# Bias add in two halves by PSUM bank, row tile 1's scores three matmul slots behind row tile 0's beside value products, whole-step turn buffers

### What is the reference?

```python
xn = layernorm(x, ln1_g, ln1_b)
qkv = xn.reshape(B, H * W, C) @ qkv_w + qkv_b          # H = W = 48, C = 768, 12 heads of 64
attn = jnp.einsum('bqc,bkc->bqk', q * scale, k)         # 2304 queries x 2304 keys a head
attn = attn + rel_h[..., :, None] + rel_w[..., None, :]
attn = jax.nn.softmax(attn, axis=-1)
out = jnp.einsum('bqk,bkc->bqc', attn, v)
x = shortcut + out @ proj_w + proj_b
return x + gelu(layernorm(x) @ mlp_w1 + mlp_b1) @ mlp_w2 + mlp_b2
```

### What does the change do?

The bias add of 768 keys becomes two adds of 384 keys, one a PSUM bank, with six partial minima and one small reduction every third step. The scores of row tile 0 are issued beside value products of row tile 1, then the other way round, each with its own semaphore pair. The two turned key tiles of a step fill one buffer, with one high copy and one subtraction for both, in alternate buffers. A value product comes two steps after its turn, not one. The output is copied in two parts at step 3, and each fold has its own spare columns, its own copy and its own step (5, 6, 7). The lines that TensorE's part loses are those of `scores`, `fold` and `step` above.

```diff
-        pT_hi = [n_.sb(f"pT_hi{i}", [P, CH], F32R) for i in range(6)]
-        pT_lo = [n_.sb(f"pT_lo{i}", [P, CH], F32R) for i in range(6)]
-        low = [n_.sb(f"low{i}", [P, 3]) for i in range(6)]
+        pT_hi = [n_.sb(f"pT_hi{i}", [P, 2, CH], F32R) for i in range(3)]
+        pT_lo = [n_.sb(f"pT_lo{i}", [P, 2, CH], F32R) for i in range(3)]
+        low = [n_.sb(f"low{i}", [P, 6]) for i in range(6)]
+        lowest = [n_.sb(f"lowest{i}", [P, 1]) for i in range(6)]
...
-        fold_ps = turn_ps[1][:, :, WIDE:2 * WIDE].rearrange("p r (t d) -> p r t d", d=HD)
-        turned_half = [turn_ps[i][:, :, 0:WIDE].rearrange("p r (t i) -> p r t i", i=HD) for i in range(2)]
         row_tiles = [slice(0, HD), slice(HD, P)]
 
-        def in_token_order(tile):
-
-            return tile.rearrange("p (t r i) -> p r t i", r=2, i=HD)
+        def turn_banks(g, s):
+            return turn_ps[(g + s + 1) % 2]
...
+                def score(g, p, s, r, i):
+                    qt, c = s // 3, s % 3
+                    rows, at = row_tiles[r], slice(qt * P, (qt + 1) * P)
+                    key = (g // NCH % 2) * TOK + (i // 2) * (TOK // 2) + c * CH
+                    if i == 0:
+                        wait(pe, added[r], 9 * g + s)
+                    last = pe.matmul(score_ps[:, r, 0:CH], qg[p][rows, i % 2, at], keys[rows, key:key + CH],
+                                     start=(i == 0), stop=(i == 2))
+                    if i == 2:
+                        last.then_inc(scored[r], 1)
+
+                def value(product, r, j):
+                    g2, p2, u = product
+                    rows, kt = row_tiles[r], 2 * u + j // 2
+                    part = (pT_hi, pT_lo)[j % 2][u % 3]
+                    last = pe.matmul(out_ps[:, r, 0:CH].rearrange("p (a c) -> p a c", a=2), values[rows, kt, :],
+                                     part[rows, :, j // 2 * WIDE:(j // 2 + 1) * WIDE],
+                                     start=(kt == 0 and j == 0), stop=(kt == TT - 1 and j == 3))
+                    if r == 1 and j == 3:
+                        last.then_inc(multiplied, 1)
+
+                def fold(g, p, s):
+                    t = s - 5
+                    pe.wait_ge(oT_done, 2 * (g - 1))
                     for a in range(2):
                         for r, rows in enumerate(row_tiles):
+                            last = pe.matmul(turn_banks(g, s)[:, r, CH:CH + HD], oT[p][rows, a, t * P:(t + 1) * P],
+                                             con["fold"][rows, :], start=(a == 0), stop=(a == 1))
+                    last.then_inc(folded, 1)
+
+                def turns(g, s, turn):
+                    g2, p2, u = turn
+                    for kt in (2 * u, 2 * u + 1):
+                        for t in range(3):
+                            for r, rows in enumerate(row_tiles):
+                                at = kt % 2 * WIDE + t * HD
+                                last = pe.transpose(turn_banks(g, s)[:, r, at:at + HD],
+                                                    probs[3 * p2 + t][rows, kt * P:(kt + 1) * P], con["ident"][rows, rows])
+                    last.then_inc(turned, 1)
 
                 def step(g, p, s):
+                    turn, product, more = earlier(g, p, s, 11), earlier(g, p, s, 13), not none(g)
+                    folds = s in (5, 6, 7) and not none(g - 2)
+                    if turn or folds:
+                        wait(pe, lo_done, min(9 * g + s - 12, 9 * GROUPS))
+                    if folds:
+                        if not turn:
+                            wait(pe, halved, 3 * (g - 2) + s - 6)
+                        fold(g, p, s)
+                    if turn:
+                        if turn[2] % 3 == 0:
+                            pe.wait_ge(exped, 9 * turn[0] + 6 + turn[2] // 3 + 1)
+                        turns(g, s, turn)
+                    if s == 0 and more:
                         pe.wait_ge(q_in[p], 32 * (g // 2) + 32)
                         wait(pe, k_in, 64 * (g // NCH))
+                        if g == 0:
+                            pe.wait_ge(front["k_first"], 64)
+                    if product:
+                        if product[2] % 3 == 0:
+                            pe.wait_ge(v_in[product[2] // 3], 16 * (product[0] // NCH) + 16)
+                    if product and product[2] and more:
+                        pe.wait_ge(lo_done, 9 * product[0] + product[2] + 1)
+                        for i in range(3):
+                            score(g, p, s, 0, i)
+                            value(product, 1, i)
+                        for i in range(3):
+                            value(product, 0, i)
+                            score(g, p, s, 1, i)
+                        for r in range(2):
+                            value(product, r, 3)
+                    else:
+                        if more:
+                            for i in range(3):
+                                for r in range(2):
+                                    score(g, p, s, r, i)
                         if product:
+                            wait(pe, oT_done, 2 * product[0])
+                            pe.wait_ge(lo_done, 9 * product[0] + product[2] + 1)
+                            for j in range(4):
+                                for r in range(2):
+                                    value(product, r, j)
...
                         v.wait_ge(biased, n + 1)
-                        v.wait_ge(scored, n + 1)
-                        v.tensor_tensor_reduce(
-                            out=probs[tile][:, c * KEYS:(c + 1) * KEYS].rearrange("p (a b) -> p a b", b=CH),
-                            in0=score_ps[:, :, 0:CH], in1=bias[c][:, :].rearrange("p (a b) -> p a b", b=CH),
-                            scale=1.0, scalar=low[tile][:, c - 1:c] if c else HIGHEST, op0=ALU.add, op1=ALU.min,
-                            accum_out=low[tile][:, c:c + 1]).then_inc(added, 1)
+                        for j in range(2):
+                            v.wait_ge(scored[j], n + 1)
+                            v.tensor_tensor_reduce(
+                                out=probs[tile][:, c * KEYS + j * CH:c * KEYS + (j + 1) * CH],
+                                in0=score_ps[:, j, 0:CH], in1=bias[c][:, j * CH:(j + 1) * CH],
+                                scale=1.0, scalar=HIGHEST, op0=ALU.add, op1=ALU.min,
+                                accum_out=low[tile][:, 2 * c + j:2 * c + j + 1]).then_inc(added[j], 1)
                     turn = earlier(g, p, s, 11)
                     if turn:
                         g2, p2, u = turn
-                        for kt in (2 * u, 2 * u + 1):
-                            v.wait_ge(hi_done, TT * g2 + kt + 1)
-                            if kt % 2 and s == 6 and not none(g - 2):
-                                v.wait_ge(halved, g - 1)
-                            v.tensor_tensor(in_token_order(pT_lo[kt % 6][:, :]), turned_half[kt % 2],
-                                            in_token_order(pT_hi[kt % 6][:, :].bitcast(F32)),
-                                            ALU.subtract).then_inc(lo_done, 1)
+                        v.wait_ge(hi_done, 9 * g2 + u + 1)
+                        if s in (5, 6, 7) and not none(g - 2):
+                            v.wait_ge(halved, 3 * (g - 2) + s - 4)
+                        v.tensor_tensor(pT_lo[u % 3][:, :, :], turn_banks(g, s)[:, :, 0:CH],
+                                        pT_hi[u % 3][:, :, :].bitcast(F32), ALU.subtract).then_inc(lo_done, 1)
+                    if c == 2 and not none(g):
+                        v.wait_ge(added[1], n + 1)
+                        v.tensor_reduce(lowest[tile][:, :], low[tile][:, :], axis=AX.X, op=ALU.min).then_inc(lowered, 1)
...
-                        for kt in (2 * u, 2 * u + 1):
-                            act.wait_ge(turned, TT * g2 + kt + 1)
-                            wait(act, multiplied, TT * g2 + kt - 5)
-                            act.activation(in_token_order(pT_hi[kt % 6][:, :]), turned_half[kt % 2],
-                                           ACT.Copy).then_inc(hi_done, 1)
-                    if s == 2 and not none(g - 2):
-                        act.wait_ge(multiplied, TT * (g - 1))
+                        act.wait_ge(turned, 9 * g2 + u + 1)
+                        wait(act, multiplied, 9 * g2 + u - 2)
+                        act.activation(pT_hi[u % 3][:, :, :], turn_banks(g, s)[:, :, 0:CH], ACT.Copy).then_inc(hi_done, 1)
+                    if s in (5, 6, 7) and not none(g - 2):
+                        act.wait_ge(folded, 3 * (g - 2) + s - 4)
+                        wait(act, summed, g - 2)
+                        act.activation(halves[:, :, s - 5, :], turn_banks(g, s)[:, :, CH:CH + HD], ACT.Copy).then_inc(halved, 1)
+                    if s == 3 and not none(g - 2):
+                        act.wait_ge(multiplied, 9 * (g - 1))
                         wait(act, folded, 3 * (g - 3))
```

(46 more changed lines are left out.)

### What did one profiled run look like?

One profiled execution on the slowest core, in us unless ns is written; L12 is line 12 of the kernel. 1 busy time (PEld: TensorE's weight loads), 2 busy tenths in 40 slices (PEclk: granted clock), 3 DMA queues, 4 the chain that ended last, 5 costly groups with the idle time before them and its releaser, 6 DMA issues. The chain is left out here.

```text
span 2940.0 us, 71160 instructions
## 1 busy us (share of the span) xinstructions
PE 2799.7 (95%) x27108; PEld 2577.9 (88%) x27108; DVE 1951.8 (66%) x3960; ACT 1632.8 (56%) x3516; POOL 1303.0 (44%) x1611
## 2 busy tenths in 40 slices
PE   6999996999999999999999999798999999999999
PEld 6999995878888888888888888688999999999999
DVE  7632225999999989999999999576444444443443
ACT  4433325988989889889989899543111111111110
POOL 3200006888888888888888788364000001000000
PEclk9999997999999999999999999999999999999999
DMA  5568774132121231221321211396210115210101
GB/s 163 185 192 251 233 232 124 37 69 65 40 63 46 59 69 46 54 67 37 69 64 41 63 46 35 123 298 228 95 49 33 48 48 193 80 48 32 48 17 49
DMA packets 274835, 274.98 MB, mean 94 GB/s; under 512 B 98241, under 2 KB 247233, under 8 KB 274433
## 3 DMA queue, kind: packets, MB, share of 16 engines
q1 hardware_dynamic: 265232, 229.99, 27.1%
q0 software_dynamic: 9328, 41.29, 4.5%
HBM read 172.36 MB, written 98.87 MB: 92 GB/s over the span
## 5 line engine op out<-in xcount | busy, mean ns | idle before, releaser
L796 POOL TENSOR_TENSOR pr_o<-rel 128x384 f32<-128x384 f32 x864 | 704.6, 840 | 122.8 <-DVE low L877 86.2
L889 DVE TENSOR_TENSOR pT_lo<-turn_ps,pT_hi 128x384 fp32r<-128x384 f32 x1296 | 680.5, 552 | 87.8 <-ACT halves L928 41.9
L919 ACT ACTIVATE pT_hi<-turn_ps 128x384 fp32r<-128x384 f32 x1296 | 617.4, 490 | 144.3 <-PE turn_ps L847 102.4
L937 ACT ACTIVATE probs<-probs,low 128x768 f32<-128x768 f32 x648 | 605.1, 934 | 16.1 <-DVE low L877 16.1
L863 PE MATMUL out_ps<-pT_hi,values 64*128 64x384 f32 x2592 | 554.7, 420 | 0.4 <-ACT oT L924 0.2
L847 PEld LDWEIGHTS turn_ps<-ident,probs 64*128 64x128 f32 x7776 | 431.5, 141 | 107.4 <-DVE pT_lo L889 53.6
L847 PE MATMUL turn_ps<-ident,probs 64*128 64x64 f32 x7776 | 462.9, 223 | 27.9 <-DMA values<-v_parts 13.9
L863 PE MATMUL out_ps<-pT_lo,values 64*128 64x384 f32 x2592 | 442.4, 333 | 0.0
L796 POOL TENSOR_TENSOR bias<-rel 128x384 f32<-128x384 f32 x432 | 353.9, 840 | 69.3 <-DVE low L877 69.3
L1381 ACT ACTIVATE pr_o<-ml_h_ps,ml_b 128x384 f32<-128x384 f32 x96 | 55.7, 582 | 498.2 <-PE ml_h_ps L1199 498.2
L1302 POOL COPY ml_b<-mlp_b 128x3 f32<-128x3 f32 x16 | 5.5, 345 | 676.1 <-ACT pr_o L1381 663.4
(11 more groups left out here) (145 smaller groups left out, 5530.2 us busy)
## 6 DMA issues: line engine op xcount, KB each, us to landing
qk_parts<-qkv_parts SPq DMA_DIRECT2D x72, 384.0 KB, 2.8
ml_raw<-in_w_up SPq DMA_DIRECT2D x16, 1152.0 KB, 6.0
ml_raw<-in_w_down SPq DMA_DIRECT2D x16, 1152.0 KB, 5.4
rel_q<-qk_parts POOLq DMA_DIRECT2D x48, 288.0 KB, 4.7
v_parts<-qkv_parts SPq DMA_DIRECT2D x36, 384.0 KB, 3.5
queries<-qk_parts SPq DMA_DIRECT2D x72, 192.0 KB, 3.5
keys<-qk_parts SPq DMA_DIRECT2D x48, 288.0 KB, 6.2
keys<-qk_parts SPq DMA_DIRECT2D x72, 192.0 KB, 3.5
```

The lines of the kernel that those rows point to most:

```text
L796: last = pool.tensor_tensor(bias[c][:, half * CH:(half + 1) * CH].rearrange("p (a h w) -> p a h w", h=BH, w=BW), rows, cols, ALU.add)
L889: v.tensor_tensor(in_token_order(pT_lo[kt % 6][:, :]), turned_half[kt % 2], in_token_order(pT_hi[kt % 6][:, :].bitcast(F32)), ALU.subtract ...
L919: act.activation(in_token_order(pT_hi[kt % 6][:, :]), turned_half[kt % 2], ACT.Copy).then_inc(hi_done, 1)
L937: act.activation(at, at, ACT.Exp, scale=-1.0, bias=low[tile][:, 2:3], accum_out=sums[p2][:, qt, c:c + 1]).then_inc(exped, 1)
```

### How long did it take before?

| what | value |
|---|---|
| time, median of 3 | 2947.08 us (2946.04 to 2953.05) |
| profiled execution | 2941.59 us, span 2940.0 us, granted clock 0.988 |
| PE / PEld busy | 2799.7 us (95%) / 2577.9 us (88%) |
| VectorE (DVE) busy | 1951.8 us (66%) |
| ScalarE (ACT) busy | 1632.8 us (56%) |
| GpSimd (POOL) busy | 1303.0 us (44%) |

### What happened to the run time?

Run time went down by 3.9%.

The kernel after takes 2831.99 us (median of 4, 2827.32 to 2839.18), beside 2948.14 us of the kernel before on the same chip: a ratio of 0.9606, 95% interval 0.9581 to 0.9631.

A forecast was written before the change was run, and what follows sets the result against it. VectorE's own work, 17.7 us a group, was to set the pace; with gaps a group takes 18.4 us instead of 19.2. 0.8 us times 72 groups is 58 us, and 2947 - 58 = 2889 us, range 2855 to 2930.

The forecast's parts named there:

- the two circles and the wait for the folds were the idle time: Attention phase: scores and add waiting for each other (44.4 us), subtraction waiting for the folds' copy (15.3 us); 1.6 us a group.
- VectorE works 17.7 us a group: VectorE in attention, after the change: half adds 1.0, wide subtraction 0.87, small instructions 0.1 us a step, nine steps.
- the work stays level: VectorE in attention: its own work stays about level with the 17.6 us a group of before.
- two engines near 17.5 us a group in order leave a gap of 0.7 us: VectorE and ScalarE in attention: they do not run without gaps, so a group was taken as 18.4 us.
- VectorE alone sets the pace: Attention phase after the change: VectorE's own work, 17.7 us a group, was expected to set the pace.
- ScalarE stays near 17.3 us: ScalarE in attention: saves nine fixed parts, adds three small copies, and stays near 17.3 us a group.
- The way to the other side, with half adds of 0.62 us and late exponentials: Attention: costlier half adds, exponentials waiting for the new reduction; VectorE 19.5 us a group, 2968 us; chance of slower 0.07.

### Why was the prediction wrong: right circles, VectorE's own work priced too high?

**The main cause of the measured outcome.** Before, TensorE and VectorE stood in two circles in each step: scores, bias add, next scores; and turn, copy, subtraction, next turn, with a stop for the copy of the folds once a group. The change shortened both, and the two parts together were worth more than their sum. With the half adds alone the kernel took 2927.6 us (a ratio of 0.9914 to the kernel before on the same chip), with the turn buffers alone (whole-step buffers, later value products, folds spread over three steps) 2904.7 us (0.9841), with both, but the scores in one block ahead of the value products, 2839.8 us (0.9620), with all of the change 2832.0 us (0.9606). 113 us for both stand against 25 + 48 = 73 us for each alone. What the half adds do, they do because each bank is waited for and released by itself: with the same two half adds, but both banks waited for and released at once, the kernel took 2939.5 us (0.9982), a step of 2.10 us; with a wait and a release for each bank, 2839.8 us. The Trainium skill, "PSUM — Partial Sum Buffer", section "PSUM bank collisions raise a hardware error", has PSUM guarded by semaphores for each bank and quadrant, and calls the guard by bank the simple version. The scores of the kernel after are guarded by bank; no run here shows a collision.

**That the two circles and the wait for the folds were the idle time: right.** In 500 us of attention the scores' wait for the add fell from 44.4 us to 6.5, the turns' wait for the subtraction from 18.7 us to none, the subtraction's wait for the copy of the folds from 15.3 us to none. A group of nine steps fell from 19.2 us to 17.8.

**That VectorE works 17.7 us a group: the step that failed.** The prediction set down 1.0 us a step for two half adds, 0.87 for the wide subtraction and 0.1 for the small reductions and the rest, 9 x 1.97 = 17.7. From start to start two half adds held the engine 0.96 us, the wide subtraction 0.87 as forecast, and the small instructions 0.04: 16.8 us a group. That is 0.9 us too much, 65 us over 72 groups. That the work stays level was right (16.9 us before). The price of 17.7 looked sound beside the 17.6 us that VectorE was recorded as busy before, but a recorded duration is longer than what the instruction holds the engine, and of those 17.6 us about 0.7 were short waits. So 2.3 us a group could be gained before, not 1.6.

**That two engines near 17.5 us a group in order leave a gap of 0.7 us: near in size, without its reason.** It rested on no row. Between VectorE's own 16.8 us and the 17.8 us of a group lie 1.0 us, but not as a gap in every step. In steps without folds there is next to none: they take 1.82 to 1.88 us with no recorded wait on VectorE. 0.4 us are the stops at the change of head: 12.2 us of waits for scores in ten places, up to 4.2 us long, while TensorE waited 11.4 us for the values of the next head. The other 0.6 are the steps with folds. Work 0.9 too high and gap 0.3 too low make the forecast of 18.4 us a group against 17.8 measured: 0.6 x 72 = 43 us of the 58 that were missed. (By recorded durations, 17.3 us of work and 0.5 of idle time, the work is the larger miss too.) The remaining 15 us are not in the traces, whose spans differ by 102.7 us and not by 116: of the executions that were profiled, the one before was 6.6 us faster than its median and the one after 7.2 us slower.

**That VectorE alone sets the pace: incomplete.** In the three steps with folds TensorE does. TensorE's timeline after the change, the first score of each of three such steps:

```profile
1207.33 0.42 PE L809 MATMUL score_ps<-keys 64*128 64x384 f32 x1
...
1209.38 0.42 PE L809 MATMUL score_ps<-keys 64*128 64x384 f32 x1
...
1211.43 0.42 PE L809 MATMUL score_ps<-keys 64*128 64x384 f32 x1
```

They are 2.05 us apart, and TensorE's timeline has no idle time between them, where VectorE's work would allow some 1.87. From 1207.33 to the same score of the next group, at 1224.64, are 17.3 us; the waits at the change of head add 12.2 / 28.1 = 0.4 us a group, together 17.7 of the 17.8 measured.

**That ScalarE stays near 17.3 us: too high.** It worked 456.97 / 28.1 = 16.3 us; one copy of 768 columns (0.81 us) replaced two of 0.49. It was not the bound, so it cost the forecast nothing.

**The way to the other side, with half adds of 0.62 us and late exponentials: did not come.** The half add held 0.48 us, and ScalarE's wait for the new reduction was 7.1 us in 500. The 19.5 us a group given for this way do not follow from its terms either: 9 x (1.24 + 0.87 + 0.1) is 19.9.

**What the stagger of the scores beside the value products did.** With a whole add it is harmful: staggered scores with one add of 768 keys took 3203.0 us (ratio 1.0857), a step of 2.60 us, since the add waits for the later bank and releases both at its end. With half adds it is not harmful, and no gain of it is measured (0.9606 with, 0.9620 without, intervals overlapping).

**What stays open.** With the copy and the subtraction in two pieces, and all else as after, the kernel took 2856.2 us (0.9689), so the merged instructions, on VectorE and ScalarE together, are worth some 24 us. What the buffers bring beyond that was not split among the whole-step double buffer, the value product two steps after its turn, and the folds taken one a step; folds apart from the rest were not tried.

### What carries over to other kernels?

Where two engines in order wait for each other in more than one circle, price each circle (start of the producer, its end, the consumer, the way back) beside the work of each engine, and take the longest: removing one circle gives little while the next is as long, and the last one removed seems to give it all. When every circle is shorter than the busiest engine's work, take that work as the step, priced from start to start where the engine never waits and not by recorded durations; then look for the steps in which another engine has more to do, and for the stops that do not come in every step. Cutting an instruction in two paid here by the earlier release and not by the cut: the same cut with one release was 1.4% slower than the whole add in the same place.

### What did the runs show of the hardware that was not expected?

An instruction on VectorE held the engine for less than its recorded duration: half adds recorded with 0.55 us follow each other every 0.48 us, wide subtractions recorded with 0.95 us hold 0.87. Costs are better read from start to start. The Trainium skill, "VectorE: DVE Perf Modes", section on the TRN2 errata, gives (N+151)/0.96 ns for an fp32 add of two tensors. Worked out from it, 557 ns for 384 columns and 957 for 768 are estimates. The recorded means of the fp32 subtractions here, with one operand in PSUM, are 552 ns (384 columns, before) and 953 ns (768, after) and agree within 1%; the time for which the engine is held is some 0.08 us less.

The add that took a running minimum as its bound held VectorE 0.94 us, the one with a constant 0.88 us (with the turn buffers alone, from 1212.34 to 1213.22 us). The small last reduction that replaced the running minimum held 0.06 us every third step.
